# Layer norm roots from GpSimd to ScalarE, norms in two steps, and a running sum that begins with a copy

### What does this kernel compute?

```python
def _layernorm(x, axis=-1, eps=1e-05):
    m = jnp.mean(x, axis=axis, keepdims=True)
    v = jnp.var(x, axis=axis, keepdims=True)
    return (x - m) / jnp.sqrt(v + eps)

x = x + attn(_layernorm(x))          # 16 heads of 64, 4 key/value heads, softmax over 1024 keys
x = x + xattn(_layernorm(x), ctx)    # 16 heads of 16, 64 context rows in each batch
x = x + ffn(_layernorm(x))           # routing to 64 tiles, a small spline, y normed again

# inside attn
scores = jnp.einsum('bqhd,bkhd->bhqk', xq, xk)
probs = jax.nn.softmax(scores.astype(jnp.float32), axis=-1)
out = jnp.einsum('bhqk,bkhd->bqhd', probs, xv)
...
# end of ffn
y = (y - mu) / jnp.sqrt(var + EPS_LN) * norm_gamma + norm_beta
```

### Which lines change?

The root of the variance is no longer a power on GpSimd but exp(-0.5 ln(var + eps)) on ScalarE, and VectorE makes the bias, -mean times root, in one instruction where GpSimd took two. The norm of four tiles is put in the plan as two entries of two tiles, one step apart; the root has a step of its own before them. Some empty steps are dropped. The first add of VectorE's running sum, over the exponentials of steps 0 and 1, becomes a copy of step 0 into PSUM and an add to it.

```diff
@@ x_prep
     plan.put("x_stats", t)
     yield LATE
-    plan.put("x_norm", t)
-    yield LATE
+    plan.put("x_rstd", t)
+    for pair in range(NT // 2):
+        yield LATE
+        plan.put("x_norm", t, pair)
     yield EARLY
@@ tail
     plan.put("stats", j, 1)
     yield LATE
-    plan.put("norm", j, 1)
-    yield LATE
+    plan.put("rstd", j, 1)
+    for pair in range(nt // 2):
+        yield LATE
+        plan.put("norm", j, 1, pair)
     yield EARLY
...
         plan.put("x2", j, pair)
-        yield EARLY if pair == 0 else LATE
+        if pair < nt // 2 - 1:
+            yield EARLY
     plan.put("stats", j, 2)
...
     plan.put("pick_one", j)
-    yield LATE
     yield EARLY
...
     plan.put("stats", j, 3)
     yield LATE
-    plan.put("norm", j, 3)
+    plan.put("rstd", j, 3)
     for pair in range(nt // 2):
         yield LATE
+        plan.put("norm", j, 3, pair)
+        if pair:
+            plan.put("gamma", j, pair - 1)
+            plan.put("x3", j, pair - 1)
+    yield LATE
+    for pair in range(nt // 2 - 1, nt // 2):
         plan.put("gamma", j, pair)
         plan.put("x3", j, pair)
@@ attention
-            if kt:
-                plan.put("add", u, kt)
+            plan.put("add" if kt else "begin", *((u, kt) if kt else (u,)))
@@ ScalarE
-            def normalise(space, src, dst):
-                for i in range(space.nt):
-                    scalar.activation(dst[:, i, :], src[:, i, :], ACT.Identity, bias=space.rstd[:, 3, i:i + 1],
-                                      scale=space.rstd[:, 1, i:i + 1]).then_inc(S["normed"])
+            def root(space, *stage_and_key):
+
+                act.wait_ge(*ahead_of("moments", *stage_and_key))
+                act.wait_ge(*ahead_of("normed", *stage_and_key))
+                act.wait_ge(*after("eps", "eps"))
+                scalar.activation(space.rstd[:, 0, :], space.moments[:, :, 1], ACT.Ln, bias=eps[:, 0:1]).then_inc(S["ln_var"])
+                act.wait_ge(*after("ln_var", *stage_and_key))
+                scalar.activation(space.rstd[:, 0, :], space.rstd[:, 0, :], ACT.Exp, scale=-0.5).then_inc(S["rstd"])
+
+            def normalise(space, src, dst, pair):
+                for i in range(2 * pair, 2 * pair + 2):
+                    scalar.activation(dst[:, i, :], src[:, i, :], ACT.Identity, bias=space.rstd[:, 1, i:i + 1],
+                                      scale=space.rstd[:, 0, i:i + 1]).then_inc(S["normed"])
@@ VectorE
+            def norm_bias(space, *stage_and_key):
+                dve.wait_ge(*ahead_of("normed", *stage_and_key))
+                dve.wait_ge(*after("rstd", *stage_and_key))
+                vector.scalar_tensor_tensor(out=space.rstd[:, 1, :], in0=space.moments[:, :, 0], scalar=-1.0,
+                                            in1=space.rstd[:, 0, :], op0=ALU.mult, op1=ALU.mult).then_inc(S["norm_bias"])
...
+            def begin(u):
+                dve.wait_ge(*after("exp", "scores", u, 0))
+                dve.wait_ge(*after("prob_sum0", "add", u - 1, KT - 1))
+                vector.tensor_copy(running_sum[:, :], prob_slot(u, 0, 0)).then_inc(S["prob_sum0"])
+
             def add(u, kt):
                 probabilities = prob_slot(u, kt, 0)
                 dve.wait_ge(*after("exp", "scores", u, kt))
-                so_far = running_sum[:, :] if kt > 1 else prob_slot(u, 0, 0)
                 total = running_sum[:, :] if kt < KT - 1 else prob_sum[0][:, :]
...
-                vector.tensor_tensor(total, so_far, probabilities, ALU.add).then_inc(S["prob_sum0"])
+                vector.tensor_tensor(total, running_sum[:, :], probabilities, ALU.add).then_inc(S["prob_sum0"])
@@ GpSimd
-            def rstd(space, stage, *key):
-                epsilons, roots = before("var_eps", stage, *key), before("rstd", stage, *key)
-                pool.wait_ge(*after("moments", stage, *key))
-                pool.wait_ge(*ahead_of("normed", stage, *key))
-                gpsimd.tensor_scalar(space.rstd[:, 0, :], space.moments[:, :, 1], EPS, None, ALU.add).then_inc(S["var_eps"])
-                pool.wait_ge(S["var_eps"], epsilons + 1)
-                gpsimd.tensor_scalar(space.rstd[:, 2, :], space.moments[:, :, 0], -1.0, None, ALU.mult).then_inc(S["var_eps"])
-                pool.wait_ge(*after("minus_half", "minus_half"))
-                pool.wait_ge(S["var_eps"], epsilons + 2)
-                gpsimd.tensor_tensor(space.rstd[:, 1, :], space.rstd[:, 0, :], minus_half[:, 0:space.nt],
-                                     ALU.pow).then_inc(S["rstd"])
-                pool.wait_ge(S["rstd"], roots + 1)
-                gpsimd.tensor_tensor(space.rstd[:, 3, :], space.rstd[:, 2, :], space.rstd[:, 1, :],
-                                     ALU.mult).then_inc(S["rstd"])
```

More of the change, by code:

```diff
@@ L96 @@
 SIGNALS = {
-    "ones": {"ones": 1}, "minus_half": {"minus_half": 1}, "padding": {"padding": 6},
-    "x_stats": {"bn_stats": NT, "moments": NT, "var_eps": 2, "rstd": 2}, "x_norm": {"normed": NT},
+    "ones": {"ones": 1}, "eps": {"eps": 1}, "padding": {"padding": 6},
+    "x_stats": {"bn_stats": NT, "moments": NT}, "x_rstd": {"ln_var": 1, "rstd": 1, "norm_bias": 1}, "x_norm": {"normed": 2},
     "x_T": {"x_T": 1}, "x_split": {"xT_high": 1, "xT_low": 1},
@@ L107 @@
         "scores": {"key_scores": 2, "exp": 1}, "attend": {"attended": 2}, "raw_out": {"raw_out": 1},
-    "add": {"prob_sum0": 1, "prob_sum1": 1},
+    "begin": {"prob_sum0": 1}, "add": {"prob_sum0": 1, "prob_sum1": 1},
     "sums": {"sums": 1}, "inv": {"ln_sum": 1, "inv_sum": 1}, "heads": {"heads_out": 1},
@@ L113 @@
     "out_proj": {"out_proj": 1}, "residual_bias": {"residual_bias": 1}, "x1": {"x1": 1, "bn_stats": 1},
-    "stats": {"moments": NT_TIMES, "var_eps": 2, "rstd": 2}, "norm": {"normed": NT_TIMES},
+    "stats": {"moments": NT_TIMES}, "rstd": {"ln_var": 1, "rstd": 1, "norm_bias": 1}, "norm": {"normed": 2},
     "norm_T": {"norm_T": 1}, "output_bias": {"output_bias": 1}, "norm_ev": {"normT": 1},
@@ L349, in tail @@
         plan.put("x2", j, pair)
-        yield EARLY if pair == 0 else LATE
+        if pair < nt // 2 - 1:
+            yield EARLY
     plan.put("stats", j, 2)
     yield LATE
-    plan.put("norm", j, 2)
-    yield LATE
+    plan.put("rstd", j, 2)
+    for pair in range(nt // 2):
+        yield LATE
+        plan.put("norm", j, 2, pair)
     yield EARLY
@@ L447, in prologue @@
     plan.put("ones")
-    plan.put("minus_half")
+    plan.put("eps")
     plan.put("padding")
@@ L451, in prologue @@
     plan.put("x_stats", 0)
-    plan.put("x_norm", 0)
+    plan.put("x_rstd", 0)
+    for pair in range(NT // 2):
+        plan.put("x_norm", 0, pair)
     for c in range(KC):
@@ L455, in prologue @@
     plan.put("x_stats", 1)
+    plan.put("x_rstd", 1)
     for c in range(KC):
         plan.put("x_split", 0, c)
-    plan.put("x_norm", 1)
+    for pair in range(NT // 2):
+        plan.put("x_norm", 1, pair)
     plan.put("split_k")
@@ L596, in __init__ @@
         self.moments = new("moments", nt, 2)
-        self.rstd = new("rstd", 4, nt)
+        self.rstd = new("rstd", 2, nt)
         self.directions = self.d[:, :].rearrange("p (i d) -> p i d", i=nt)
@@ L677, in build @@
         rows_sb, (v_bias, o_bias, bout2, gamma, beta, cb2, knots, temperature, out_scale) = views("rows_sb", ROWS)
-        minus_half = sb("minus_half", [P, NT])
+        eps = sb("eps", [P, 1])
         wq_hl = sb("wq_hl", [P, 2, KC, H * HD], F32R)
@@ L905, in x_T @@
             def x_T(t, c):
-                pe.wait_ge(*after("normed", "x_norm", t))
+                pe.wait_ge(*after("normed", "x_norm", t, NT // 2 - 1))
                 pe.wait_ge(*freed("x_T", t, c))
@@ L1033, in norm_T @@
             def norm_T(j, k, c):
-                pe.wait_ge(*after("normed", "norm", j, k))
+                pe.wait_ge(*after("normed", "norm", j, k, tiles_of(j) // 2 - 1))
                 pe.wait_ge(*freed("norm_T", j, k, c))
@@ L1157, in soft, with x_rstd, rstd, x_norm @@
                 return main.c[:, :, :].rearrange("p a b -> p (a b)")[:, k * (HD + 1):(k + 1) * (HD + 1)]
-            def normalise(space, src, dst):
-                for i in range(space.nt):
-                    scalar.activation(dst[:, i, :], src[:, i, :], ACT.Identity, bias=space.rstd[:, 3, i:i + 1],
-                                      scale=space.rstd[:, 1, i:i + 1]).then_inc(S["normed"])
[L1164 to L1169, removed]
+            def root(space, *stage_and_key):
[5 more added lines that the diff above has]
+                scalar.activation(space.rstd[:, 0, :], space.rstd[:, 0, :], ACT.Exp, scale=-0.5).then_inc(S["rstd"])
+            def x_rstd(t):
+                root(main, "x_rstd", t)
+            def rstd(j, k):
+                root(spaces[j], "rstd", j, k)
+            def normalise(space, src, dst, pair):
+                for i in range(2 * pair, 2 * pair + 2):
+                    scalar.activation(dst[:, i, :], src[:, i, :], ACT.Identity, bias=space.rstd[:, 1, i:i + 1],
```

(43 more changed lines are left out.)

### What does the profiler show before the change?

The page is one execution under the profiler, slowest core; times in us unless marked ns, Lnnn a source line. Parts: engine busy times, 40 slices in busy tenths (PEclk is TensorE's granted clock), DMA queues, the critical chain, the costliest instruction groups (busy, mean ns, idle before and its releaser), DMA issues. The chain is left out here.

```text
span 1988.6 us, 27744 instructions
## 1 busy us (share of the span) xinstructions
PE 1806.5 (91%) x9300; PEld 882.4 (44%) x9300; DVE 1156.8 (58%) x2621; ACT 1165.5 (59%) x1571; POOL 1010.9 (51%) x1010
## 2 busy tenths in 40 slices
PE   3999999999999989999999989989999989998962
PEld 2644454454644445354454435445464434444441
DVE  5365547556466655747457565655637565666454
ACT  3456756657466655666566665665746664666432
POOL 3344546555545554545644554554654455546623
PEclk7799999989999999999999989999999999999985
DMA  5200000100200000010200000010010000000000
GB/s 154 45 12 1 1 12 1 22 12 12 54 12 1 1 22 1 1 32 1 65 12 1 1 1 22 1 22 12 12 43 1 1 1 22 1 1 1 22 0 11
DMA packets 96606, 32.32 MB, mean 16 GB/s; under 512 B 76304, under 2 KB 90704, under 8 KB 96464
## 3 DMA queue, kind: packets, MB, share of 16 engines
q1 hardware_dynamic: 96464, 30.56, 7.4%
HBM read 13.48 MB, written 4.19 MB: 9 GB/s over the span
## 5 line engine op out<-in xcount | busy, mean ns | idle before, releaser
L1237 ACT ACTIVATE probs<-key_scores 128x1024 f32<-128x1024 f32 x512 | 524.3, 1024 | 521.6 <-PE key_scores L969 396.1
L1799 POOL TENSOR_TENSOR prob_sum<-prob_sum,probs 128x512 f32<-128x512 f32 x384 | 506.7, 1320 | 124.3 <-ACT probs L1237 95.7
L989 PE MATMUL attended<-probs,v_all 128*64 128x512 f32 x2048 | 567.3, 627 | 0.1
L1481 DVE CUSTOM_DVE_ANT_0 relu<-max_scores,relu 128x512 f32<-128x512 f32 x512 | 332.9, 688 | 352.5 <-PE max_scores L947 351.6
L969 PE MATMUL key_scores<-q_high,k_chain 64*128 64x512 f32 x2048 | 464.9, 450 | 41.1 <-ACT probs L1237 40.0
L969 PEld LDWEIGHTS key_scores<-q_high,k_chain 64*128 64x128 f32 x2048 | 194.9, 187 | 492.0 <-issue 242.4
L1228 ACT ACTIVATE relu<-max_scores 128x1024 f32<-128x1024 f32 x256 | 261.3, 1021 | 38.4 <-PE max_scores L947 38.2
L947 PE MATMUL max_scores<-k_max,q_high 64*128 64x512 f32 x1024 | 216.5, 419 | 46.8 <-DVE row_max L1481 40.2
L1497 DVE TENSOR_TENSOR running_sum<-running_sum,probs 128x512 f32<-128x512 f32 x320 | 221.9, 693 | 16.8 <-ACT probs L1237 7.9
L1795 POOL TENSOR_TENSOR prob_sum<-probs 128x512 f32<-128x512 f32 x64 | 82.8, 1294 | 265.1 <-PE misc L999 255.0
L969 PE MATMUL key_scores<-q_low,k_chain 64*128 64x512 f32 x1024 | 205.7, 398 | 0.0
(11 more groups left out here) (422 smaller groups left out, 2054.8 us busy)
## 6 DMA issues: line engine op xcount, KB each, us to landing
k_chain<-k_chain SPq DMA_DIRECT2D x32, 256.0 KB, 3.7
shift_row<-row_max SPq DMA_DIRECT2D x512, 0.5 KB, 2.0
buf_a<-in_x SPq DMA_DIRECT2D x8, 512.0 KB, 4.0
k_max<-k_max SPq DMA_DIRECT2D x16, 256.0 KB, 3.7
x_in<-in_x SPq DMA_DIRECT2D x7, 512.0 KB, 4.5
out_x<-buf_b SPq DMA_DIRECT2D x7, 512.0 KB, 2.9
heads_out<-in_qkv_wT SPq DMA_DIRECT2D x1, 1536.0 KB, 8.8
wo<-in_o_wT SPq DMA_DIRECT2D x1, 1024.0 KB, 6.9
```

Source lines behind the costliest of these rows:

```text
L989: tensor.matmul(attended[head * HD:(head + 1) * HD, :], v_all[:, kt, g * HD:(g + 1) * HD], prob_slot(u, kt, head), start=kt == 0, stop=kt ...
L1237: scalar.activation(probs[(u * KT + kt) % len(probs)][:, :, :], key_scores[:, :, :], ACT.Exp).then_inc(S["exp"])
L1481: vector.tensor_tensor_reduce(out=relu[:, head, :], in0=max_scores[:, head, :], in1=relu[:, head, :], scale=1.0, scalar=-3.4e38, op0=ALU.a ...
L1799: gpsimd.tensor_tensor(prob_sum[1][:, :], prob_sum[1][:, :], probabilities, ALU.add).then_inc(S["prob_sum1"])
```

### How long did it take before?

| | |
|---|---|
| time, median of 3 runs | 1996.29 us (1988.17 to 1996.49) |
| the profiled execution's own time | 1990.71 us |
| span of its profile | 1988.6 us |
| TensorE busy | 1806.5 us (91%) |
| VectorE busy | 1156.8 us (58%) |
| ScalarE busy | 1165.5 us (59%) |
| GpSimd busy | 1010.9 us (51%) |
| root on GpSimd, power of 128x4 (L1759), 29 times | 1037 ns median |
| small exponential on ScalarE, 128x16 (L1326) | 0.21 us |

### What was expected?

TensorE, busy in 91% of the span, was taken to bound the kernel, with idle time left to win. The terms 10 + 4 + 3 = 17 us off 1996 us gave 1979 us, range 1962 to 1993 us.

### Did it help?

Change in run time: -1.4%.

The changed kernel takes 1965.42 us (median of 4 runs, 1960.13 to 1966.95) against 1994.18 us for the kernel before (4 runs). The ratio is 0.9857, with a 95% interval of 0.9829 to 0.9885: 28.8 us less by the medians. The forecast was 1979 us, with a range of 1962 to 1993 us.

What follows compares the result with a forecast made beforehand.

Steps and rivals of the forecast that it cites:

- the norms in two steps: Beside the attention, 27 four-tile norms split: 0.5 us each, 13 us, less 3 us for added ScalarE instructions and VectorE's wait.
- the copy: VectorE's running sum: copy plus add save 0.1 to 0.4 us in 64 units, 6 to 25 us; TensorE sees 4 us.
- the root at the open ends: Prologue and closing chain: 0.8 us for each of three norms, as much for the prologue's first, half the second: 3 us.
- The way in which it might have become slower: VectorE's row maxima wait for ScalarE's late root, about 1.5 us at 27 norms: 2010 us; slower by over 0.5%: 0.08.

### Why was the prediction right in direction and range, and too small?

The forecast was 1979 us, within 1962 to 1993 us, from a sum of 17 us: 10 for the norms in two steps, 4 for the copy, 3 for the root at the open ends. The kernel took 1965.42 us, 28.8 us less than before.

**The main cause is the copy that begins VectorE's running sum.** Alone in the kernel before it took the time from 1991.28 to 1972.84 us, 18.4 us; with everything else changed and the copy left out, 18 of the 28.8 us were missing. The first add had two SBUF operands and ran beside a GpSimd add, 1656 ns at the median; now a copy (688 ns) and an add (693 ns) stand in two different steps. In VectorE's busy time that is little, about 8 us. What the traces show to count is that the add in the second step is 0.96 us shorter, because the buffer of exponentials that ScalarE needs next is freed by it. ScalarE's waits for the running sum fell from 46.1 us (38 times) to 12.6 us (5 times) in the changed kernel and to 18.4 us (8 times) with the copy alone.

**The copy was counted at 4 us and measured 18.** This is the step that failed. The prediction priced it by VectorE's busy time, 6 to 25 us, and took 4 us of that as seen by TensorE; the only wait on VectorE that it had named was the one for the row maxima. That wait did not fall in the changed kernel (34.3 us before, 38.7 after). The path was another: VectorE's add frees a buffer, ScalarE's exponential waits for the buffer, and TensorE's scores wait for the exponential. This path is seen, and it is not all of the 18 us. With the copy alone TensorE waited 7.4 us less for the exponentials and 2.3 us less for the row maxima, and its same 9300 matmuls took 8.1 us less, at a mean granted clock of 0.961 against 0.955. Between the change without its copy and the whole change the same three are 5.8, 3.2 and 10.7 us. So about half of what the copy is worth lies in TensorE's busy time, for which the prediction had no term. The copy also unloads GpSimd, whose add behind VectorE's first one took 1.61 us and now takes 1.28 us; no run separates that from the shorter add on VectorE.

**Norms in two steps were counted at 13 us less 3, and are worth about 9.** The prediction read one place, where an exponential came late behind a norm of 2.08 us, and counted 0.5 us for each of 27 norms. With the four tiles in one piece but a step between the norm and its transposes, the kernel took 1971.49 us, 9 us above the changed one by the ratios, with intervals that just overlap. TensorE's wait for exponentials was then 15.4 us and not 7.9. The size was about right. The 27 pieces at 0.5 us each were not shown: the visible wait differs by 7.5 us only. The longer waits of before (up to 4.2 us) had a second cause that the prediction did not name: ScalarE stood idle for GpSimd's root in front of the norm, 17.6 us in 16 pieces. In the kernels in which the root has a step of its own, no wait for the exponentials is longer than 1.3 us, and with the root on GpSimd ScalarE's wait for it is 1.9 us in 2 pieces; but that step was not run alone, without the others. With the norm in one piece directly before its transposes the loss was 23 us; in the profiled pair, 21.0 us apart, 8.7 us are TensorE's longer wait for the normed tiles and 6.2 us its busy time.

**The root on ScalarE was counted at 3 us, and is worth about 8.** (The pieces that the prediction gives, 0.8 us for each of three norms, 0.8 and 0.4, add up to 3.6.) With the root back on GpSimd the kernel took 1971.70 us, again with intervals that just overlap. The price of one root was well read: 0.92 us on ScalarE and VectorE against 1.63 us on GpSimd in the last tail. Three roots at 0.7 us would be 2.1 us, but the end after the last attention unit is 7.2 us shorter (107.3 against 114.5 us), and the first norm 1.4 us earlier. Of the 7.2 us, 3.4 are in the same 240 matmuls, at a granted clock of 0.75 against 0.72. What the other 1.7 us are was not isolated; two halves run side by side there in a plan with one common order, and GpSimd does other work of both.

**The new plan has a cost that the prediction did not see.** The sum had no term for the order of the steps. The change drops the step between GpSimd's choice of a tile and TensorE's transposes of it, in all seven tails beside the attention. TensorE's wait there rose from 3.0 to 15.0 us. With the one step put back, the kernel took 1953.42 us, 9 us less by the ratios.

**That the range held is in part luck.** Two misses of opposite sign met: the copy gave 14 us more than counted, and the dropped step took 9 us that were not counted. Without the second the time is 1953.42 us, below the lower bound of 1962 us.

**The way in which it might have become slower did not come.** It supposed that VectorE would wait for the root in front of its row maxima, about 1.5 us for each of 27 norms; that is 40 us, which on top of the forecast would be 2019 us and not the 2010 us given. VectorE did wait for the root, 17.0 us in 11 pieces beside the attention, but TensorE's wait for the row maxima rose by only 4.4 us.

The pieces, each by what its removal costs the changed kernel, are copy 18, split 9, root 8, less 9 for the dropped step, together 26 us of the 28.8 measured. By the intervals of the ratios each is uncertain by 6 to 7 us either way, so that the sum comes out so close proves little. The copy's share is clear of this; the other three are barely so.

### What carries over to other kernels?

For an instruction that frees a buffer, its own length counts less than who stands behind the buffer: before pricing a change on one engine, list what the next engine on the loop (here ScalarE) waited for, not only what the bottleneck waited for. One place in a timeline shows that a cause exists, not that it makes up the whole of a row of waits; count the places, and ask for each what the neighbour itself had waited for. The waits also show only a part of what a change gives: look at the busy time of the bottleneck as well. And where a step between a producer and its reader is taken out of a plan, look at whether the reader on the busiest engine still finds its data ready.

### What did the runs show of the hardware?

**An add with two SBUF operands on VectorE and GpSimd's adds keep each other out.** Two places of VectorE's first add in the timeline of the kernel before (start us, us, what):

```profile
138.19 0.70 DVE L1497 TENSOR_TENSOR running_sum<-probs 128x512 f32<-128x512 f32 x1
...
472.90 1.29 POOL L1795 TENSOR_TENSOR prob_sum<-probs 128x512 f32<-128x512 f32 x1 [7.13 <-PE misc L999]
473.81 0.94 DVE L1497 TENSOR_TENSOR running_sum<-probs 128x512 f32<-128x512 f32 x1
```

At 138 us GpSimd is idle and the add takes 0.70 us. At 473.81 GpSimd's add still runs for 0.38 us, and VectorE's ends 0.56 us after it (474.75 against 474.19). At 159.31, where VectorE's add takes 1.66 us, GpSimd's add of 159.12 still runs for 1.10 us, and VectorE's again ends 0.56 us after it (160.97 against 160.41). Of the 64 first adds 63 begin while a GpSimd add runs, and they end 0.54 to 0.68 us after it. So VectorE's add does not get on until GpSimd's is done. GpSimd's next add, which began at 160.49 while VectorE was at work, took 1.61 us, where it takes 1.28 us undisturbed. The Trainium skill's page SBUF — State Buffer, section "Who interferes with whom", has a VectorE instruction with two SBUF inputs contend with a GpSimd instruction that reads SBUF, and calls the pair of ports that the two share an exclusive lock. The trace agrees: both engines lose time, the later one each time. The same section has a VectorE instruction with at most one SBUF input, outside the two-port modes, not contend with GpSimd. The trace agrees here too: the copy from SBUF into PSUM and the add of PSUM and SBUF are never stretched in the changed kernel (min/median/max ns):

```profile
L1543 DVE TENSOR_TENSOR running_sum<-running_sum,probs x384: 672/695/700, 77.0 to 1847.5; 128x512 f32<-128x512 f32 x192
L1531 DVE COPY running_sum<-probs x64: 673/688/696, 67.5 to 1835.6; 128x512 f32<-128x512 f32 x64
```

**A wait of TensorE can cost clock as well.** In the kernel before TensorE stood idle for 4.21 us until 399.79. The pair of score matmuls behind it took 0.80 us, where the same pair one step earlier (393.37) took 0.50 us. The matmuls, and the row of that stretch, with the granted clock third from the end:

```profile
399.79 0.80 PE L969 MATMUL key_scores<-q_high,k_chain 64*128 64x512 f32 x2 [4.21 <-ACT probs L1237]
...
399.70:403.00 3.30, 3.21 (x14) 2.38 (x15) 0.96 (x3) 2.02 (x4) 3.14 (x3) 0.50 0.28 60
```

That is the lower of TensorE's two levels, 1.2 GHz; from 406 to 420 us it is 1.00 (2.4 GHz). In the changed kernel that wait is gone, and the granted clock from 380 to 396 us, around the same piece of the plan, is 1.00. The whole executions, all with the same 9300 matmuls:

| kernel | span, us | TensorE busy, us | mean granted clock |
|---|---|---|---|
| before | 1988.6 | 1806.5 | 0.955 |
| the copy alone | 1971.5 | 1798.4 | 0.961 |
| everything but the copy | 1978.9 | 1807.6 | 0.957 |
| norm in one piece, right before its transposes | 1979.0 | 1803.1 | 0.959 |
| norm in one piece, a step ahead | 1970.0 | 1803.5 | 0.958 |
| root on GpSimd | 1971.4 | 1803.4 | 0.958 |
| changed | 1958.0 | 1796.9 | 0.962 |
| changed, with the dropped step put back | 1954.4 | 1799.6 | 0.962 |

So 9.6 of the 30.6 us between the profiled spans of before and after lie in TensorE's busy time and not in its idle time. The share is not settled to a microsecond, since the clock also moves between executions of one kernel: the ten of everything but the copy went from 1974.53 us at 0.962 to 1988.12 us at 0.952. And less idle time does not always mean less busy time: with the dropped step put back it is 6.3 us less idle than the changed kernel and 2.7 us more busy. That fewer waits are the reason for the higher clock is seen at the place above, and for the whole kernels it was not tested by itself.
